# The routing search moved into the norm stage, and the last batch's gate moved into the experts stage

**Profile.** One profiled execution on the slowest core, in us unless ns is written; L12 is line 12 of the kernel. 1 busy time (PEld: TensorE's weight loads), 2 busy tenths in 40 slices (PEclk: granted clock), 3 DMA queues, 4 the chain that ended last, 5 costly groups with the idle time before them and its releaser, 6 DMA issues. The chain is left out here.

```text
span 1736.7 us, 29429 instructions
## 1 busy us (share of the span) xinstructions
PE 1496.6 (86%) x10384; PEld 1078.5 (62%) x10384; DVE 1174.6 (68%) x3646; ACT 867.0 (50%) x1700; POOL 493.5 (28%) x453
## 2 busy tenths in 40 slices
PE   3269999999974989988998889988974999999996
PEld 2159999999963434454445434543443899989996
DVE  6767765567524778778777787777775787546651
ACT  2136656666620445443554355435433666656663
POOL 2015434544450012101211121112102345444453
PEclk9579999999986789998899899988786999999998
DMA  3815445555324243332333333333004445435552
GB/s 97 293 51 146 116 121 139 123 145 138 85 25 107 62 102 80 66 86 80 84 69 78 91 83 76 67 87 86 1 26 147 132 114 147 117 93 123 134 123 25
DMA packets 103184, 172.04 MB, mean 99 GB/s; under 512 B 11200, under 2 KB 83776, under 8 KB 99904
## 3 DMA queue, kind: packets, MB, share of 16 engines
q1 hardware_dynamic: 78464, 136.08, 28.4%
q0 software_dynamic: 24576, 34.10, 11.0%
HBM read 123.48 MB, written 50.59 MB: 100 GB/s over the span
## 5 line engine op out<-in xcount | busy, mean ns | idle before, releaser
L1680 ACT ACTIVATE expo_a<-bankB_a 128x1024 f32<-128x1024 f32 (+3 forms) x384 | 298.9, 810 | 305.4 <-PE bankB_a L1607 302.9
L987 DVE TENSOR_TENSOR h_lo<-act_f,h_hi 128x512 fp32r<-128x512 f32 x256 | 177.0, 691 | 246.2 <-ACT h_hi L944 245.4
L1590 PE MATMUL bankA_a<-sk_a,sq_a 63*128 63x512 f32 (+3 forms) x768 | 249.4, 455 | 65.1 <-DVE first_top_a L1767 23.1
L942 ACT ACTIVATE act_f<-up 128x512 f32<-128x512 f32 x256 | 155.4, 607 | 287.9 <-PE up L838 286.7
L855 PE MATMUL down<-w_hi,h_hi 128*128 128x256 f32 x1024 | 295.9, 289 | 0.0
L855 PE MATMUL down<-w_hi,h_lo 128*128 128x256 f32 x1024 | 289.3, 283 | 0.0
L855 PE MATMUL down<-w_lo,h_hi 128*128 128x256 f32 x1024 | 289.3, 283 | 0.0
L1590 PEld LDWEIGHTS bankA_a<-sk_a,sq_a 63*128 63x128 f32 x768 | 118.3, 205 | 248.2 <-DVE first_top_a L1767 105.8
L1515 POOL TENSOR_SCALAR_AFFINE_SELECT expo_a<-expo_a 128x512 f32<-128x512 f32 x128 | 81.6, 640 | 540.2 <-ACT expo_a L1680 540.2
L838 PE MATMUL up<-xs_hi,w_hi 128*128 128x512 f32 x512 | 206.4, 403 | 2.8 <-DVE xs_lo L965 2.8
L981 DVE TENSOR_TENSOR w_lo<-w_in,w_hi 128x256 fp32r<-128x256 f32 x480 | 183.0, 420 | 29.8 <-ACT w_hi L910 29.1
(11 more groups left out here) (193 smaller groups left out, 2326.6 us busy)
## 6 DMA issues: line engine op xcount, KB each, us to landing
w_in<-in_L_ffn_w_dram SPq DMA_DIRECT2D x60, 1024.0 KB, 5.5
table<-row_n SPq DMA_DIRECT2D x8, 1056.0 KB, 5.7
row_n<-x SPq DMA_DIRECT2D x8, 1024.0 KB, 10.1
sq_a<-q_rows SPq DMA_DIRECT2D x32, 256.0 KB, 5.0
sk_a<-k_rows SPq DMA_DIRECT2D x32, 256.0 KB, 7.1
xin<-in_L_attn_x_dram SPq DMA_DIRECT2D x4, 1024.0 KB, 9.5
q_rows<-qk_hi_a SPq DMA_DIRECT2D x16, 256.0 KB
q_rows<-qk_lo_a SPq DMA_DIRECT2D x16, 256.0 KB
```

What stands on the lines that cost most here:

```text
L942: act.activation(act_f[:, j % 2, :], up[:, j % 2, :], ACT.Gelu)
L987: dve.tensor_tensor(h_lo[:, k % HR, :], act_f[:, j % 2, :], h_hi[:, k % HR, :].bitcast(F32), ALU.subtract).then_inc(h_ready, 1)
L1590: pe.matmul(bankA[:, k, 0:k1 - k0], sq[rows, slot(g, b), h % 2, qt * P:(qt + 1) * P], sk[rows, slot(g, b), h % 2, k0:k1], start=True, stop ...
L1680: ringB.emptied(act.activation(ex[:, i % NX, p:G:2, 0:HALF - cols(i)], bankB[:, p, :, 0:HALF - cols(i)], ACT.Exp, scale=SCALE))
```

**Old kernel.**

- time, median of 3 (lowest to highest): 1743.63 us (1738.63 to 1746.76)
- profiled execution: its time, its span: 1738.39 us, 1736.7 us
- mean granted TensorE clock: 0.907 of full speed
- busy: TensorE, VectorE, ScalarE, GpSimd: 1496.6, 1174.6, 867.0, 493.5 us

**Computes.**

```python
x = x + 0.5 * ffn(layernorm(x), gate_w, w1, w2)
x = x + attention(layernorm(x), W1, b1, Wp, bp)     # 16 heads, causal
x = x + 0.5 * ffn(layernorm(x), gate_w, w1, w2)

def ffn(x, gate_w, w1, w2):
    probs = softmax(einsum('BTC,CE->BTE', x, gate_w))
    top_p, top_idx = top_k(transpose(probs, (0, 2, 1)), 256)   # each expert takes 256 tokens of each batch
    xin = take_along_axis(x[:, None], top_idx[..., None], axis=2)
    y = einsum('BElH,EHC->BElC', gelu(einsum('BElC,ECH->BElH', xin, w1)), w2)
    return zeros.at[b_idx, top_idx].add(y * top_p[..., None])
```

**Patch.** The first pair's search, its first two lists and the gather of the first unit move from the first experts block into the norm block; the second pair's rows, transposes and scores stand between its rounds. The first `w1` load and the copy of `x` to the accumulator move there too. In both experts blocks the first unit's rows are transposed first, and the weights of the first expert are split behind them, those of `w2` beside the first steps of the unit. The scatter-adds of the first experts block's last unit move into the attention block. In attention the last batch's search starts four steps earlier, the ties, ranks and lists and half of the output projection go beside its last group, and the first `w1` load and the gather of the first unit are issued there. The last batch's statistics, rows, transposes and gate leave the attention block and run beside units 0 and 1 of the second experts block (`Tail`), whose own search of the second pair starts at unit 2. The core of the diff:

```diff
+            feed_w1(feed, sp, 0)
+            for b, g in pairs[0]:
+                gate_table(g, sp, 0, table, b)
+            sp.dma_start(x1, x.rearrange("b t c -> (b t) c")).then_inc(c.acc_init, 16)
+            for b, g in pairs[1]:
                 gate_table(g, sp, 0, table, b)
...
+            for out, value in written[0]:
+                pool.wait_ge(out, value)
+            feed_list(feed, pool, 0, r.index_ready)
+            feed_rows(feed, pool, 0)
...
+            pe.wait_ge(c.made, c.MADE)
+            for n in range(DIGITS):
+                route_count(r, pe, 0, n, at).then_inc(r.counted, 1)
+                if n in SECOND_TURNS:
+                    m = SECOND_TURNS[n]
+                    gate_turn(pairs[1][m % 2][1], pe, m // 2, c.ident)
+                if n in SECOND_SCORES:
+                    g = gates[SECOND_SCORES[n]]
+                    g.turn_ring.wait_emptied(pe, 3)
+                    gate_score(g, pe, c.gate, wide(g))
+                if n == SECOND_BACK:
+                    for b, g in pairs[1]:
+                        gate_score_turn(g, pe, b, score(g), c.ident).then_inc(g.score_ready, 1)
+            route_ties(r, pe, 0, at).then_inc(r.counted, 1)
+            route_rank(r, pe, 0, at).then_inc(r.counted, 1)
+            for u in range(2):
+                route_list(r, pe, u, (u, 0), at).then_inc(r.listed, 1)
...
+            for b in range(2):
+                dve.wait_ge(x_loaded[b], 16)
+                gate_stats(gates[b], dve, chains[b], xin[b])
+            for b in range(2):
+                gate_rows(gates[b], dve, 0, xin[b])
+            for b in range(2, 4):
+                dve.wait_ge(x_loaded[b], 16)
+                gate_stats(gates[b], dve, chains[b], xin[b])
+            for b, g in pairs[0]:
+                gate_score_copy(g, dve, b, wide(g))
+            for b, g in pairs[0]:
+                softmax_front(b, g)
+            for b, g in pairs[0]:
                 gate_softmax_back(g, dve, chains[b], 0, prob, b)
-    return [[(g.table_out, 32) for g in pair] for pair in pairs]
+            for b, g in pairs[0]:
+                dve.wait_ge(g.prob_ready, 1)
+            route_open(r, dve, search, 0)
+            gate_rows(gates[2], dve, 0, xin[2])
+            for n in range(DIGITS):
+                dve.wait_ge(r.counted, n + 1)
+                route_kept(r, dve, search, n, at)
+                route_add(r, dve, search)
+                route_next(r, dve, search, 0, n)
+                if n == 0:
+                    gate_rows(gates[3], dve, 0, xin[3])
+                if n in SECOND_COPIES:
+                    b = SECOND_COPIES[n]
+                    gate_score_copy(gates[b], dve, b, wide(gates[b]))
+            route_split(r, dve, 0)
+            for b, g in pairs[1]:
+                softmax_front(b, g)
+            dve.wait_ge(r.counted, DIGITS + 1)
+            route_fill(r, dve, search, at)
+            for b, g in pairs[1]:
+                gate_softmax_back(g, dve, chains[b], 0, prob, b)
+            dve.wait_ge(r.counted, DIGITS + 2)
+            route_place(r, dve, search, 0, at)
+            for u in range(2):
+                route_hot(r, dve, (u, 0), 0, 2 * s.TT)
+                dve.wait_ge(r.listed, u + 1)
+                route_index(r, dve, u, (u, 0), at)
+            r.dve_steps, r.counted_first, r.listed_first = search.n, DIGITS + 2, 0
+    return written
...
+def feed_rows(f, pool, u):
+    pool.wait_ge(f.list_ready, u + 1)
+    pool.sem_inc(f.pool_steps, 1)
+    for q in range(f.s.Q):
+        pool.indirect_dma_start(f.rows[:, u % 2, q, :], None, f.table,
+                                bass.IndirectOffsetOnAxis(f.lists[:, u % 4, q:q + 1], 0)).then_inc(f.gathered[u % 2], 16)
...
+        self.STATS = {(0, 2): (0, 4), (0, 3): (4, 8)}
+        self.MOMENTS = (0, 4)
+        self.ROWS = {(0, 5): (0, 4), (0, 6): (4, 8)}
+        self.TURN = {(1, 0): 0, (1, 1): 1, (1, 2): 2, (1, 3): 3}
+        self.TAKE = {(1, 1): 0, (1, 2): 1, (1, 3): 2, (1, 4): 3}
+        self.SCORE, self.COPY, self.BACK = (1, 4), (1, 5), (1, 5)
+        self.FRONT, self.EXP, self.PROB, self.OPEN = (1, 6), (1, 6), (1, 7), (1, 7)
...
+        if n == 1:
+            steps = [(0, 2 + j // 2, 1, j) for j in range(J)] + [(0, 6 + j // 4, 2, j) for j in range(J)]
+            for j in range(J):
+                PIECES.setdefault((0, j // 4), []).append((0, 2, j))
...
-    ROUNDS = {(n // 3, (1, 4, 6)[n % 3]): n for n in range(DIGITS)}
+    FIRST, PER = (0, 3) if tail is None else (2, 4)
+    ROUNDS = {(FIRST + n // PER, 1 + 2 * (n % PER)): n for n in range(DIGITS)}
...
+        def last_adds(pool):
+            add(pool, U - 1)
...
-                    add(u - 1)
-            add(U - 1)
+                    add(pool, u - 1)
             pool.wait_ge(added[U % 2], dma_total(U - 2))
             if entry is None:
+                last_adds(pool)
                 pool.wait_ge(added[(U - 1) % 2], dma_total(U - 1))
...
+                    if tail is not None and (u, j) in tail.TURN:
+                        if u:
+                            pe.wait_ge(r.index_ready, AHEAD + u)
+                        tail_turn(tail, pe, tail.TURN[u, j], spare, c.ident)
+                    if tail is not None and (u, j) == tail.SCORE:
+                        pe.wait_ge(tail.copied, 4)
+                        gate_score(tail.gate, pe, c.gate, spare[:, 0:2 * P])
+                    if tail is not None and (u, j) == tail.BACK:
+                        gate_score_turn(tail.gate, pe, tail.b, spare[:, 2 * P:4 * P], c.ident).then_inc(tail.filled, 1)
+                    if (u, j) in LISTS:
+                        if tail is not None and u == 1:
+                            pe.wait_ge(tail.gate.sub_ready, 1)
+                        if tried_by(u):
+                            pe.wait_ge(r.tried, r.STAGES + tried_by(u))
+                        route_list(r, pe, LISTS[u, j], UNITS[LISTS[u, j]], at).then_inc(r.listed, 1)
...
-            for w in (1, 2):
-                for j in range(J):
-                    weight_hi(0, w, j)
             rows_hi(0, 0)
             rows_hi(0, 1)
+            for j in range(J):
+                weight_hi(0, 1, j)
...
             rows_lo(0, 1)
             gains(0)
-            route_open(r, dve, chain, 1)
+            for j in range(J):
+                weight_lo(0, 1, j)
+            if tail is None:
+                route_open(r, dve, chain, 1)
+            else:
+                gate_chain = Chain(dve, tail.gate.dve, Gate.DVE_STEPS * tail.b)
...
+                    if tail is not None and (u, j) == tail.COPY:
+                        gate_score_copy(tail.gate, dve, tail.b, spare[:, 0:2 * P])
+                    if tail is not None and (u, j) == tail.FRONT:
+                        dve.wait_ge(tail.filled, 5)
+                        gate_softmax_front(tail.gate, dve, gate_chain, spare[:, 2 * P:4 * P]).then_inc(tail.gate.sub_ready, 1)
+                    if tail is not None and (u, j) == tail.PROB:
+                        gate_softmax_back(tail.gate, dve, gate_chain, tail.b, prob, tail.b)
+                    if tail is not None and (u, j) == tail.OPEN:
+                        dve.wait_ge(tail.gate.prob_ready, tail.b + 1)
+                        route_open(r, dve, chain, 1)
                     hidden_lo(u, j)
                     if u + 1 < U and j in (TURN_AT, TURN_AT + 1):
...
+                    if tail is not None and (u, j) in tail.STATS:
+                        for t in range(*tail.STATS[u, j]):
+                            stats_of(tail.gate, dve, gate_chain, tail.x, t)
+                    if tail is not None and (u, j) == tail.MOMENTS:
+                        moments_of(tail.gate, dve, gate_chain)
+                    if tail is not None and (u, j) in tail.ROWS:
+                        gate_rows_part(tail.gate, dve, tail.b, tail.x, *tail.ROWS[u, j])
...
-    SEARCH = {(2, 8): [("open",)], **{(2 + (9 + n) // N, (9 + n) % N): [("count", n)] for n in range(DIGITS)}}
+    SEARCH = {(2, 4): [("open",)], **{(2 + (5 + n) // N, (5 + n) % N): [("count", n)] for n in range(DIGITS)}}
+    SEARCH[3, 8] = [("ties",), ("att", 0, 0), ("att", 1, 0)]
+    SEARCH[3, 9] = [("rank",), PROJ[0], ("hots", 0)]
+    SEARCH[3, 10] = [("list", 0), PROJ[1], ("hots", 1)]
+    SEARCH[3, 11] = [("list", 1)]
+    SEARCH[3, 3] = SEARCH[3, 3] + [("fetch",)]
     END = Segment(list(once([s for g in (1, 2, 3) for s in group(g, ahead=g < 3, nxt=g < 2)], {**RESIDUAL, **SEARCH}))
-                  + [("weigh", 3, N - 2), ("ties",), ("weigh", 3, N - 1), ("sums", 3, 1), ("rank",), ("out", 3, 1)] + ATT
-                  + [("hots", 0)] + PROJ + [("list", 0), ("send",), ("gate_stats",), ("hots", 1), ("rows",)] + ROW
-                  + [("list", 1), ("gate",)], HEAD)
+                  + [("weigh", 3, N - 2), ("weigh", 3, N - 1), ("sums", 3, 1), ("out", 3, 1), ("gather",), ("att", 0, 1), ("att", 1, 1)]
+                  + PROJ[2:] + [("send",)], HEAD)
...
```

(149 more changed lines are left out.)

159 lines of the change are left out of this document (68 added, 91 removed).

**Predicted.** Experts stages keep TensorE busy 25.00 us of 25 from the second unit, so only the gaps ahead of and between them can shrink. Gains 8 + 6 + 30 less 12 given back make 32 us: 1711 us, range 1694 to 1732.

**Effect.** Faster: a run takes 1.1% less time than it did.

| | before | after |
|---|---|---|
| median (lowest to highest) | 1745.20 us (1738.63 to 1747.37) | 1720.32 us (1715.90 to 1727.98) |
| ratio to before, 95% interval | | 0.9889 [0.9846, 0.9931] |
| profiled execution: time, span | 1738.39, 1736.7 us | 1718.21, 1716.5 us |
| mean granted TensorE clock | 0.907 | 0.909 |

By the medians the change made the kernel faster by 24.9 us; the profiled spans differ by 20.2 us, and the ratio stands for 19 us, with 12 to 27 us in its interval. All ratios here are taken from fast executions alone, so that of the last experiment leaves out one execution of 1722.54 us, over 1.5% above its fastest. The time was forecast at 1711 us.

What follows compares the result with a forecast made beforehand.

Steps and rivals of the forecast that it cites:

- the front with its boundary: Front, first experts block and first boundary: 8 us earlier, 3.5 longer, 6 shorter, together 10 to 11 us gained.
- the second boundary with its neighbours: Second boundary 30 us shorter, with 5 and 3.5 us given back around it.
- first "up" earlier: Front: the first experts block's first "up" matmul starts near 99 in place of 106.79, about 8 us earlier.
- first experts block longer: First unit of the first experts block takes more weight splits on VectorE, giving back 3 to 4 us.
- first boundary shorter: Between first experts block and attention: last scatter-adds no longer hold the block change; 6 us of TensorE's 11.2 us wait.
- second boundary shorter: Between attention and second experts block: "up" follows near 1303 in place of 1333.88, about 30 us earlier.
- second experts block longer: Last batch's transposes and scores cost about 5 us, more splits on VectorE in the first unit 3 to 4 us.
- Delivers the first index near 83, `up` near 99: Front: search opens near 34, carries about 7 us of second-pair work; first index was at 93.50, "up" at 106.79.
- The transposes and scores join a saturated TensorE, about 5 us: Second experts block: the last batch's transposes and scores, moved into its units, give back about 5 us.
- VectorE's load, which the forecast feared: First unit of each experts stage adds splits to VectorE, already busy 19.80 of 25 us; 3 to 4 us each.
- the case for the other side: VectorE holds last attention group and both experts stages' first two units some 12 us each, TensorE's clock falls; near 1755 us; slower 0.04.

Runs made afterwards that it cites:

- the last experiment: Changed kernel with the two lists of indices one to two steps later in attention's last group; 1704.83 us, ratio 0.9737.

**Why the prediction was right, and which of its steps were not.**

The forecast was 1711 us, 32 us below before, in a range of 1694 to 1732 us. The kernel took 1720.32 us, 24.9 us below. The direction, the places and the range held; the terms did not. That the sum still came out within the range is in part luck: the front with its boundary brought twice what was forecast (21.0 us for 10.5), the second boundary with its neighbours a third (7.5 us for 21.5), and the two errors cancel in large part.

**The main cause.** The kernel became faster because the first experts block starts earlier: its first "up" product came at 89.10 us in place of 106.79. With the front, the first experts block and the first boundary changed alone, and the rest as before, the kernel took 1722.83 us, ratio 0.9883, as much as with the whole change (0.9889). With the attention's end and the second experts block changed alone it took 1736.33 us, ratio 0.9953: there the second boundary became 34.6 us shorter, and the stages on both sides of it 32.6 us longer.

| term | forecast | measured in the profiled pair |
|---|---|---|
| first "up" earlier | 8 | 17.7 |
| first experts block longer | 3 to 4 | 4.5 |
| first boundary shorter | 6 | 7.8 |
| second boundary shorter | 30 | 35.8 |
| attention's last stretch longer | 0 | 8.4 |
| second experts block longer | 5, and 3 to 4 | 19.9 |
| attention ahead of that stretch longer | 0 | 8.4 |

The measured terms sum to 20.2 us (17.7 + 7.8 + 35.8 less 4.5, 8.4, 19.9 and 8.4, with 0.1 at the end), the difference of the two spans.

**"Delivers the first index near 83, `up` near 99": mis-sized.** The search opened at 30.56 us (forecast 34) and gave the first index at 74.64, in 44.1 us; before it took 42.9. From the index to "up" it took 14.5 us (forecast 16). The forecast added about 7 us of the second pair's work to the search and took nothing off. Two things made up for that. The transposes between the rounds cost nothing. A round after and rounds before, on VectorE (L602 and L505 are the first operation of a round) and TensorE (L204 transposes the second pair), in the timelines of the changed kernel and of the kernel before:

```profile
42.40 0.27 DVE L602 TENSOR_SCALAR kept<-spare_n,digit_f 128x48 f32<-128x48 f32 x1 [0.27 <-PE spare_n L664]
...
44.13 1.10 PE L204 MATMUL turn_n<-ident,row_n 128*128 128x128 f32 x4
...
44.35 0.27 DVE L602 TENSOR_SCALAR kept<-spare_n,digit_f 128x48 f32<-128x48 f32 x1 [0.27 <-PE spare_n L664]
```

```profile
52.40 0.27 DVE L505 TENSOR_SCALAR kept<-spare,digit_f 128x48 f32<-128x48 f32 x1 [0.48 <-PE spare L567]
...
54.34 0.27 DVE L505 TENSOR_SCALAR kept<-spare,digit_f 128x48 f32<-128x48 f32 x1 [0.27 <-PE spare L567]
...
64.62 0.50 PE L567 MATMUL spare<-tries,ones 128*128 128x48 bf16 x8 [2.55 <-DVE tries L482]
...
66.97 0.50 PE L567 MATMUL spare<-tries,ones 128*128 128x48 bf16 x8 [1.85 <-DVE tries L482]
```

A round takes 1.95 us after, with four transposes in it, and 1.94 us before, without: TensorE waits for VectorE in a round (1.85 us in the last line), and the transposes stand in that wait. What did cost time after was the row writing on VectorE in the first round (4.17 us in place of 1.94) and the scores on TensorE in two rounds (2.30 us each). And the weight splits left the search: eight rounds held them before, most of them 2.35 us long (64.62 to 66.97), and they took 4.1 us more in sum than rounds without. This could be read in the trace of before and was not subtracted.

**"The transposes and scores join a saturated TensorE, about 5 us": the step that failed.** It priced the work and not the order, and put the waits at nothing. The last batch's gate is a chain from TensorE to ScalarE and back, and it was put into two queues that run in order. TensorE waited 6.6 us in unit 1 for ScalarE's copies of its transposes, and unit 1 took 34.3 us in place of 24.8. The table store stood ahead of the next weight load in SyncE's order and waited for the probabilities, so ScalarE waited 4.3 us for weights, TensorE behind it 2.1 us for VectorE, and unit 2 took 29.1 us in place of 24.8. With the copies at the head of the next step and the store behind the next loads, the units took 27.9 and 25.7 us, the block 400.8 us in place of 409.2, and the kernel 1705.53 us, ratio 0.9784; of the 14.8 us between these medians 8.4 are the block's, and the profiled pair has most of the rest in attention, whose code is the same. The block is then 11.5 us longer than before, against the 8 to 9 forecast, and 7.1 us of that are TensorE's own busy time, so the price of the work alone was near. VectorE's load, which the forecast feared, did not make unit 1 long: VectorE was busy 18.3 us of its 34, and 18.6 of the 27.9 that it took with the copies earlier.

**The last attention group was left out of the sum.** It stood only in the case for the other side ("VectorE, in order, holds the last attention group ... by some 12 us"). The stretch between the last two turned-back outputs took 24.5 us in place of 16.0. TensorE waited 4.9 us there for the one-hot tables that VectorE had only just begun; with the lists one or two steps later the stretch took 17.2 us. That kernel took 1704.83 us, ratio 0.9737, of which 7.2 us are this stretch and 9.3, in the profiled pair, attention ahead of it.

**The first boundary was right by its mechanism.** TensorE's wait for the block change fell from 11.2 to 1.1 us, of which 2.9 came back as a longer wait for the keys' rows (19.4 to 22.3), and the boundary from 49.5 to 41.7. With the scatter-adds put back it was 48.9 us; in the four kernels that have them moved it took 41.6 to 45.4. But that kernel took 1721.55 us, ratio 0.9860, no longer than the changed one, so what the shorter boundary is worth in the whole time stays open.

**The rest is, as far as the runs show, attention's own spread.** Ahead of its last stretch attention took 719.3 us before and 727.7 after. The changed code has somewhat more work there (VectorE is busy 560.3 us in place of 554.8), but over five profiled executions of it the stretch took 717.8 to 727.7 us, 721.8 on the mean, and over two of the old code 719.3 and 723.1. It took 717.8 in a kernel that differs from the changed one only after attention. Part of the distance between forecast and result is this, and so is part of the distance between any two of these medians.

**What to carry to other kernels.**

Work moved from a gap into a full stage cost more than its operations here, because it is a chain between engines: put each receiving operation at the head of the next step, and each store behind the loads of the next stage, so that no in-order queue stands at it. A search loop that passes between two engines has free time on the engine that waits; other work goes there for nothing, as long as it fits into that wait (the transposes did, the scores did not). Count what leaves a loop as well as what enters it, and when a gap closes by 36 us, look for the 36 us in the stages on both sides of it before adding them to the sum.

**What the runs showed that was not expected.**

Attention's length follows the granted TensorE clock from execution to execution. The same stages, ahead of the last stretch, in the changed kernel and in the kernel with the two orders changed (stretch, length, PE, PEld, DVE, ACT, POOL, PEclk, DMA share, GB/s):

```profile
525.50:1253.20 727.70, 647.03 (x3906) 323.50 (x3906) 560.27 (x1715) 335.65 (x460) 106.73 (x134) 0.87 0.33 76
```

```profile
525.36:1243.20 717.84, 634.71 (x3907) 312.93 (x3907) 559.85 (x1715) 334.71 (x460) 106.45 (x134) 0.89 0.33 77
```

VectorE and ScalarE are busy for the same time in both; TensorE's busy time differs by 12.3 us and its clock by 0.02. The clock does not fall at the same places. Here is the same piece of attention, between the same two transposes of outputs, first in the changed kernel, then in the one with the two orders changed: the same 70 products take 14.9 us with most of them at 1.2 GHz, and 10.4 us at 2.4 GHz. Why the clock fell in the one and not in the other is not shown.

```profile
834.39:849.27 14.88, 14.74 (x70) 6.12 (x70) 9.26 (x27) 7.36 (x9) 0.64 (x1) 0.55 0.33 99
...
832.91:843.31 10.40, 9.88 (x70) 4.29 (x70) 9.10 (x27) 7.06 (x9) 0.63 (x1) 1.00 0.25 92
```

Differences of under 10 us between kernels are better read from a stage than from the span.

The gate's exponential in unit 1 makes ScalarE load its tables twice, 1.28 us each (ScalarE's timeline after):

```profile
1349.47 1.28 ACT L250 ACT_TABLE_LOAD   x1
1350.76 0.26 ACT L250 ACTIVATE ex_a<-sub_a 128x64 f32<-128x64 f32 x1
1351.04 1.28 ACT L1111 ACT_TABLE_LOAD   x1
...
1352.33 0.60 ACT L1111 ACTIVATE act_f<-up 128x512 f32<-128x512 f32 x1
```

The Trainium skill (ScalarE: Activation LUTs, What ACT_TABLE_LOAD costs) gives about 1283 ns for the load, which the trace confirms, and a drain of about 1380 ns with every switch of set; here the operations stand 0.02 us apart or less, and no such drain is seen between them.
